# A transformer block on one core: the attention shift's transposes move from a DMA to TensorE, and the steps run in a loop

## The chip, the core and the metric

The kernel runs on one core of a Trainium2 chip. The metric is device time in microseconds from launch to end, the median of several runs. A core has TensorE (PE), which multiplies matrices out of SBUF into PSUM banks and shows weight loads as a row of their own (PEld); VectorE (DVE), ScalarE (ACT) and GpSimd (POOL) for elementwise work; and SyncE (SP), which here only issues DMAs. Each engine runs its own list of instructions in order, and they wait for one another by semaphores.

## The reference

The input x has 8 sequences of 1024 rows of 512 values, in f32. The block computes, cut to what matters:

```python
# attention with a sliding window of 256, 16 heads of 32; then a low-rank, ternary feed-forward part
q, k, v = (layernorm(x) @ W.T + b for W, b in ((Wq, bq), (Wk, bk), (Wv, bv)))
scores = einsum('bhnqd,bhnkd->bhnqk', q_blocks, k_window) / sqrt(32)      # own block and the one before
valid = (t <= s + 256) & (t >= s + 1) & (inside the sequence)
attn = softmax(where(valid, scores, -1e9)) ; o = (attn @ v_window) @ Wo.T + bo
x = x + layernorm(o)
y = layernorm(x)
h = bitlinear(y, w_fc) + gate * (y @ v.T @ fast_b.T @ u.T)                # hidden size 2048, rank 16
x = x + layernorm(bitlinear(relu(h) ** 2, w_proj))
```

`bitlinear` rounds the weights to -1, 0, 1 times a scale per row.

## The kernel before

After a preparation (weights loaded, split into f16 parts, ternary weights made and turned by PE; about 100 us), the rows are worked through in 32 steps of 256 rows, four steps to a sequence. Products that need f32 precision are made of three f16 products (high by high, high by low, low by high).

Five engines each run the same program of steps in their own version. A step has 32 slots (`SLOTS`), one for each combination of four head groups (`hg`, four heads each), two query tiles and four heads. In slot j PE computes the scores of one head and one tile of 128 queries into one of two PSUM banks, `S0` and `S1` by turns; DVE adds the mask and takes the row maximum; ACT, one slot later, takes the exponentials and their sums, and after a group's eighth slot the logarithm of the sums. The values need the exponentials with keys on the partitions, so the scores are computed a second time, transposed, into `Tb`, twelve slots later (`LAG_T`). So that `Tb` comes out normalized, the shift (maximum and log-sum of each query) is part of the matmul: it stands in partitions 96 to 127 of the query operand `QK3`, as a high and a low f16 part.

That shift is made per query (a partition each) and is wanted along the columns, so it must be turned. Before the change: POOL makes `parts` two slots after a group's last score (`LAG_PARTS`, `shift_parts`); SP one slot later issues a DMA transpose of it into `turned` (`LAG_SHIFT`, `turn_shift`); DVE five slots after the last score copies partitions 96 to 127 of `turned` to the four heads of the group in `QK3` (`LAG_PLACE`, `place_shift`); and PE waits for `shift_done` ahead of the group's first transposed score.

All other work of a step is hung into the slots by tables: a dictionary from slot to piece, shifted by whole steps through `due`. `STACK_SLOT` says when SP stacks the query and key parts of a group into `QK3` (12 DMAs from `qkp`), `X_SLOT` and `XR_SLOT` when it loads x, `A_SPLIT` and `B_SPLIT` when the layer norm's outputs are split (SP's transposes `xT` and `x2T` come two slots later). Within a slot the order of the lines in `body` decides. The lists of all 32 steps, with two steps ahead and three behind in which part of the work exists, are written out one after the other (`run_iterations`): there is no loop, and each number waited for is a constant.

Of the kernel before, what the change touches and what calls it, by code (L numbers as in the profile page):

```python
# [22 lines left out]
P = 128  # L23
# [36 lines left out]
STACK_SLOT = {21: 0, 29: 1, 37: 2, 44: 3}  # L60
X_SLOT = {28: 0}

XR_SLOT = {19: 0, 20: 1}
# [8 lines left out]
BEGIN, DRAIN = -2, 3  # L72
LAG_EXP, LAG_PARTS, LAG_SHIFT, LAG_PLACE = 1, 2, 3, 5
# [33 lines left out]
def run_iterations(eng, body):  # L107

    for t in range(BEGIN, NSTEP + DRAIN):
        body(Iteration(t, t % PER_SEQ))  # L110
# [54 lines left out]
def prepare(nc, A, W):  # L165

    with ExitStack() as ctx:
# [13 lines left out]
        idh = sb("idh", [P, P], F16)  # L181
# [80 lines left out]
        def _(g):  # L262
# [23 lines left out]
            g.tensor_copy(idh[:], idf[:])  # L286
# [67 lines left out]
        def _(pe):  # L354
            pe.wait_ge(s_pool, 3)
            for n, job in enumerate(jobs):
# [14 lines left out]
                elif job[0] == "t1":  # L371
                    _, n4, h = job
                    pe.wait_ge(s_hi_done, NW + n4 + 1)
                    for k in range(KD):
                        for mm in range(2):
                            m = 2 * h + mm
                            last = pe.transpose(bh[:, k * 256 + mm * P:k * 256 + mm * P + P],
                                                s_hi[n4 % NS][:, m * D + k * P:m * D + k * P + P], idh[:])
                elif job[0] == "t2":
                    _, c, h = job  # L380
                    pe.wait_ge(s_hi_done, NW + 4 + c + 1)
                    for m in range(8):
                        last = pe.transpose(bh[:, m * P:m * P + P],
                                            s_hi[c % NS][:, (8 * h + m) * P:(8 * h + m + 1) * P], idh[:])
# [6 lines left out]
                else:  # L391
                    _, w, c = job
                    pe.wait_ge(s_hi_done, w + 1)
                    for part, t in enumerate((s_hi, s_lo)):
                        for k in range(KD):
                            last = pe.transpose(bh[:, (part * KD + k) * P:(part * KD + k + 1) * P],
                                                t[w % NS][:, c * D + k * P:c * D + k * P + P], idh[:])
# [164 lines left out]
def steps(nc, A, W, out):  # L562

    with ExitStack() as ctx:
# [6 lines left out]
        def sem(name):  # L571
# [22 lines left out]
        turned = sb("turned", [P, TILES, P], F16)  # L594
# [19 lines left out]
        Ab, Cb = bank("Ab"), bank("Cb")  # L614
        names = """xa_in0 xa_in1 a_st a_mv a_ve a_rs a_xn a_xh a_xl xT_in0 xT_in1 x2T_in0 x2T_in1
            A_full A_free  qk_hi_done qk_lo_done stacked0 stacked1 stacked2 stacked3
            S_full S_done S_exp lse_done isum_done shift_cd shift_a shift_b parts_hi parts_done shift_in shift_done
# [21 lines left out]
        def _(sp):  # L639
# [27 lines left out]
            def turn_shift(t, hg):  # L667

                n = t * NGROUP + hg
                made, used = n + 1, n  # L670
                if not isinstance(t, int):
                    made, used = sp.to_reg(made), sp.to_reg(used)
                sp.wait_ge(W["consts"], 1)
                sp.wait_ge(M["parts_done"], made)
                need(sp, M["shift_done"], used)
                sp.dma_start(turned[:], parts[:].rearrange("p a n -> p (a n)"), transpose=True).then_inc(M["shift_in"], 16)

# [16 lines left out]
            def body(it):  # L694
                for s in range(SLOTS):
                    ok, t, p, j = lagged(it, s, LAG_SHIFT)
                    if ok and j % 8 == 7:
                        turn_shift(t, j // 8)
# [25 lines left out]
        def _(pe):  # L724
            def scores(t, p, j):
                hg, qc, r = block_of(j)
                h = hg * GROUP + r
                if qc == 0 and r == 0:

                    pe.wait_ge(M[f"stacked{hg}"], (t + 1) * 3 * GROUP * 16)  # L730
# [611 lines left out]
```

## Time and profile before

| | |
|---|---|
| median of 3 runs | 2378.68 us (2378.28 to 2381.59) |
| the profiled execution | 2378.28 us, span 2376.6 us |
| mean granted clock of TensorE | 0.976 |
| busy: PE, PEld, DVE, ACT, POOL | 2217.4, 1645.5, 1696.3, 1643.4, 1355.0 us |
| idle of ACT ahead of the transposed scores, waiting for PE | 413.7 us |
| idle of POOL waiting for ACT's log-sums | 258.4 us |

The span runs from the first to the last instruction. PE's matmuls are pipelined: a single one's duration (272 ns for 256 columns) holds the time through the array, and the distance between two starts is what it costs in a stream. An idle time stands with what ended it; on an engine that is not the bound it costs nothing.

### The profile page before, as it was taken

Reading aid. Unit: us, or ns where it says so; the run is one execution under the profiler, and the core shown is the slowest. Engines: PE = TensorE matmul, PEld = TensorE weight load, DVE = VectorE, ACT = ScalarE, POOL = GpSimd, SP = SyncE. Lnnn points to the kernel's source line nnn. Section 1 sums busy time; section 2 is a strip of 40 time slices with the busy share of each in tenths; the row PEclk is TensorE's granted clock in tenths of the full one; section 3 lists DMA queues with packets and bytes.
Section 4 is the critical chain, followed back from the end, with each engine's and each line's share of the span. In section 5 each row is a group of like instructions: output and inputs, shape, how many; then the busy total and the mean of one; then the engine's idle time right before and its main releaser. Section 6 shows DMA issues by size and latency. Waiting matters only on the chain.

```text
span 2376.6 us, 60643 instructions
## 1 busy us (share of the span) xinstructions
PE 2217.4 (93%) x20124; PEld 1645.5 (69%) x20124; DVE 1696.3 (71%) x4247; ACT 1643.4 (69%) x4613; POOL 1355.0 (57%) x2473
## 2 busy tenths in 40 slices
PE   3267899999999999999999999999999999999998
PEld 2244677777777777777777777777777777777665
DVE  7535677777777777777777777777777777777754
ACT  4326777677767777677766777677776777677762
POOL 2023566566656666666665666665665666655553
PEclk9588999999999999999999999999999999999999
DMA  6112223322223222222222232232222322232210
GB/s 224 27 44 69 59 62 72 76 70 61 63 69 72 60 68 73 73 62 71 60 66 69 66 74 63 71 71 62 63 64 74 73 70 60 73 67 53 59 30 27
DMA packets 323336, 159.90 MB, mean 67 GB/s; under 512 B 203456, under 2 KB 293568, under 8 KB 322512
## 3 DMA queue, kind: packets, MB, share of 16 engines
q1 hardware_dynamic: 323024, 156.03, 26.7%
q8 instruction: 161, 2.64, 0.5%
q14 instruction: 151, 1.24, 0.2%
HBM read 46.83 MB, written 16.78 MB: 27 GB/s over the span
## 4 chain that ended last, share of the span: by engine, by line
PE 82%; SPq 5%; DMA 3%; ACT 2%; DVE 2%; issue 1%; POOL 0%; POOLq 0%; ACTq 0%; DVEq 0%
PE Ab L781 19%; PE F L836 19%; PE F L863 15%; PE Cb L781 9%; PE Ob L771 7%; PE Tb L754 6%; PE S L740 5%; SPq L691 5%; PE F L848 3%; DMA x2T<-xs 2%; DMA xT<-xs 1%; ACT PT L924 1%; ACT Sm L910 0%; DVE lnst L1044 0%; DVE Sm L1027 0%
## 5 line engine op out<-in xcount | busy, mean ns | idle before, releaser
L924 ACT ACTIVATE PT<-Tb 128x384 f32<-128x384 f32 x896 | 438.8, 490 | 418.9 <-PE Tb L754 413.7
L910 ACT ACTIVATE Sm<-Sm,nmax 128x384 f32<-128x384 f32 (+2 forms) x1024 | 584.2, 571 | 129.7 <-DVE nmax L1027 126.1
L1027 DVE CUSTOM_DVE_ANT_0 Sm<-S,mask,scales 128x384 f32<-128x384 f32 (+2 forms) x1024 | 572.2, 563 | 120.6 <-PE S L740 109.9
L836 PE MATMUL F<-x2T,t 128*128 128x256 f16 x4096 | 489.1, 272 | 0.0
L863 PE MATMUL F<-t,r 128*128 128x512 f16 x2048 | 483.5, 379 | 0.7 <-DVE r L1129 0.7
L836 PEld LDWEIGHTS F<-x2T,t 128*128 128x128 f16 x4096 | 397.9, 98 | 52.2
L781 PE MATMUL Ab<-xT,w_attn 128*128 128x256 f16 x3072 | 384.5, 276 | 37.0 <-DMA xT<-xs 32.3
L781 PEld LDWEIGHTS Ab<-xT,w_attn 128*128 128x128 f16 x3072 | 294.0, 99 | 95.5 <-issue 49.3
L1239 POOL TENSOR_SCALAR_AFFINE_SELECT PT<-PT 128x256 f32<-128x256 f32 x512 | 260.8, 513 | 173.5 <-ACT PT L924 172.7
L863 PEld LDWEIGHTS F<-t,r 128*128 128x128 f16 x2048 | 195.5, 98 | 201.0 <-ACT r L974 4.6
L740 PE MATMUL S<-QK 96*128 96x384 f16 (+2 forms) x1280 | 315.4, 280 | 10.3 <-DVE nmax L1027 10.3
L1256 POOL TENSOR_TENSOR sq<-r 128x512 f32<-128x512 f32 x256 | 272.5, 1064 | 81.1 <-ACT r L974 79.3
L754 PE MATMUL Tb<-QK 128*128 128x256 f16 (+1 forms) x1792 | 295.5, 247 | 23.5 <-ACT PT L924 21.5
L1208 POOL TENSOR_TENSOR lnrs<-lnve,nhalf 128x1 f32<-128x1 f32 x256 | 166.7, 651 | 173.8 <-DVE lnve L1099 60.3
L1236 POOL TENSOR_SCALAR_AFFINE_SELECT PT<-PT 128x256 f32<-128x256 f32 x384 | 184.9, 482 | 134.0 <-ACT PT L924 132.1
L754 PEld LDWEIGHTS Tb<-QK 128*128 128x128 f16 x1792 | 170.8, 98 | 102.3 <-ACT PT L924 28.7
L1129 DVE TENSOR_TENSOR r<-sq,r 128x512 f16<-128x512 f32 x256 | 188.5, 737 | 57.1 <-POOL sq L1256 29.3
L974 ACT ACTIVATE r<-F,c 128x256 f32<-128x256 f32 x512 | 211.8, 467 | 15.8 <-PE F L848 13.9
L1244 POOL TENSOR_TENSOR qkp<-qk,qkp 128x512 f16<-128x512 f32 x128 | 159.3, 1245 | 72.6 <-DVE qkp L1076 72.6
L781 PE MATMUL Ab<-w_attn,xT 128*128 128x256 f16 x1536 | 189.2, 273 | 9.5 <-ACT qk L948 9.5
L910 ACT ACTIVATION_READ_ACCUMULATOR Sm<-Sm,nmax 128x1 f32 x1024 | 197.9, 193 | 0.0
L771 PE MATMUL Ob<-PT,V 128*32 128x128 f32 (+1 forms) x3584 | 194.1, 334 | 0.0
(158 smaller groups left out, 3007.7 us busy)
## 6 DMA issues: line engine op xcount, KB each, us to landing
QK<-qkp SPq DMA_DIRECT2D x1536, 32.0 KB, 1.9
xa<-in_x SPq DMA_DIRECT2D x64, 256.0 KB, 2.9
x<-in_x SPq DMA_DIRECT2D x64, 256.0 KB, 3.0
out<-yc SPq DMA_DIRECT2D x64, 256.0 KB, 2.2
stage<-in_w_fc SPq DMA_DIRECT2D x4, 1024.0 KB, 9.2
stage<-in_w_proj SPq DMA_DIRECT2D x4, 1024.0 KB, 5.8
turned<-parts SPq DMA_TRANSPOSE x128, 2.3
stage<-in_Wq SPq DMA_DIRECT2D x1, 1024.0 KB, 5.5
```

What stands on the lines that cost most here:

```text
L740: mm = pe.matmul(Sb[j % 2][:, place * P:(place + n) * P], Q3[0:ST, h, qc * P:(qc + 1) * P], K3[0:ST, h, slot * P:(slot + n) * P], start=Tr ...
L754: mm = pe.matmul(Tb[:, col:col + width], K3[:, h, ring + key:ring + key + P], Q3[:, h, q0:q0 + width], start=True, stop=True, skip_group_c ...
L771: mm = pe.matmul(Ob[r * HD:(r + 1) * HD, q0:q0 + width], V[:, c, h * HD:(h + 1) * HD], src[:, blk * P:blk * P + width], start=(first and k ...
L781: mm = pe.matmul(outp, a(pa, k), b(pb, k), start=(n == 0), stop=(n == 3 * KD - 1), skip_group_check=True)
L836: pe.matmul(Fb[b][:, half * STEP:(half + 1) * STEP], W["t1"][:, k, mc * P:(mc + 1) * P], x2T[:, part, k, :], start=(half == 0 and k == 0 a ...
L863: mm = pe.matmul(o[:, :], r2[:, part, m, i * P:(i + 1) * P], W["t2"][:, m, :], start=(m == 0 and part == 0), stop=(m == KH - 1 and part == 1),
L910: act.activation(blk, blk, ACT.Exp, bias=nmax[:, hg % 2, j % 8:j % 8 + 1], scale=-1.0, accum_out=sums[:, hg % 2, j % 8:j % 8 + 1]).then_in ...
L924: act.activation(PT[:, n % NPT].rearrange("p b n -> p (b n)"), Tb[:, 0:WIN], ACT.Exp, bias=1.0, scale=c_score).then_inc(M["T_exp"], 1)
L974: ins = act.activation(r32[:, b, half * STEP:(half + 1) * STEP], Fb[b][:, half * STEP:(half + 1) * STEP], ACT.Relu, scale=W["c1"][:, 2 * m ...
L1027: v.tensor_tensor_reduce(Sm[:, j % NSM, c0:WIN], Sb[j % 2][:, c0:WIN], W["mask"][:, c0:WIN], W["c"][:, 3:4], 3e38, ALU.add, ALU.min, nmax[ ...
L1239: g.affine_select(out=blk, in_=blk, compare_op=ALU.is_ge, fill=zero, base=0, pattern=[[0, 2], [1, P]], channel_multiplier=-1).then_inc(M[" ...
L1256: g.tensor_tensor(sq32[:, m % 2], r32[:, m % 2], r32[:, m % 2], ALU.mult).then_inc(M["r2_sq"], 1)
```

## The change

Four things.

1. The DMA transpose is gone. In its place PE makes two transposes by matmul per group (`shift_transposes`, weights the 32 columns of `parts`, the identity streaming), three slots after the group's last score and just ahead of that slot's scores, into 128 f32 columns of the same PSUM bank that the scores leave unused. They wait for `parts_done` and for the bank. `parts` shrinks to 32 columns a tile and gets two buffers.
2. DVE's `place_shift` reads that PSUM bank instead of `turned`, and comes four slots after the last score instead of five. The scores that use this bank next wait for `shift_done`.
3. The tables move: stacking one or two slots later, x loaded at slot 24 instead of 28, the residual's x at 16 and 17 instead of 19 and 20. In slot 22 the second `xT` transpose and the first group's stack now meet, and in slot 31 the `x2T` transpose and the second group's; the transposes come first in `body`.
4. Steps 5 to 28 are a loop of six passes over a body of four steps; the steps before and after are written out as they were. Inside the loop the numbers waited for are computed in registers. In the changed program's lists stand 317 register instructions for PE, 339 for ACT, 233 for DVE, 174 for POOL and 11 for SP, and one compare-and-branch each.

The diff (places that only rename the identity are left out):

```diff
@@ -57,10 +57,10 @@
 QK_POS, V_POS = (0, 1, 3, 5), (2, 4)
-STACK_SLOT = {21: 0, 29: 1, 37: 2, 44: 3}
-X_SLOT = {28: 0}
-
-XR_SLOT = {19: 0, 20: 1}
+STACK_SLOT = {22: 0, 31: 1, 38: 2, 45: 3}
+X_SLOT = {24: 0}
+
+XR_SLOT = {16: 0, 17: 1}
 WO_SLOT = {18: (0, 0), 19: (0, 1), 21: (1, 0), 23: (1, 1)}
@@ -69,8 +69,8 @@
 
-BEGIN, DRAIN = -2, 3
-LAG_EXP, LAG_PARTS, LAG_SHIFT, LAG_PLACE = 1, 2, 3, 5
+BEGIN, FIRST, DRAIN = -2, 5, 3
+LAG_EXP, LAG_PARTS, LAG_SHIFT, LAG_PLACE = 1, 2, 3, 4
 LAG_T, LAG_TEXP, LAG_MASK, LAG_PV, LAG_OT_HI, LAG_OT_LO = 12, 13, 14, 16, 17, 18
@@ -106,7 +106,13 @@
 
-    for t in range(BEGIN, NSTEP + DRAIN):
+    for t in range(BEGIN, FIRST):
+        body(Iteration(t, t % PER_SEQ))
+    n = (NSTEP - 3 - FIRST) // PER_SEQ
+    with eng.Fori(0, n, 1) as i:
+        for q in range(PER_SEQ):
+            body(Iteration(i * PER_SEQ + (FIRST + q), (FIRST + q) % PER_SEQ))
+    for t in range(FIRST + n * PER_SEQ, NSTEP + DRAIN):
         body(Iteration(t, t % PER_SEQ))
...
@@ -591,7 +596,6 @@
         parts = W["parts"]
-        turned = sb("turned", [P, TILES, P], F16)
         PT = sb("PT", [P, NPT, 3, P], F32)
@@ -612,9 +616,15 @@
         Ab, Cb = bank("Ab"), bank("Cb")
+        SHIFT = slice(2 * WIN, 2 * WIN + STEP)
+
+        def shift_rows(j):
+
+            return Sb[j % 2][:, :].bitcast(F16)[ST:P, SHIFT]
+
         names = """xa_in0 xa_in1 a_st a_mv a_ve a_rs a_xn a_xh a_xl xT_in0 xT_in1 x2T_in0 x2T_in1
             A_full A_free  qk_hi_done qk_lo_done stacked0 stacked1 stacked2 stacked3
-            S_full S_done S_exp lse_done isum_done shift_cd shift_a shift_b parts_hi parts_done shift_in shift_done
+            S_full S_done S_exp lse_done isum_done shift_cd shift_a shift_b parts_hi parts_done shift_full shift_done
             T_full T_exp T_masked PV_done OT_hi OT_lo
@@ -663,17 +673,6 @@
                              xs[:].rearrange("p a d -> p (a d)"), transpose=True).then_inc(M[f"x2T_in{i}"], 16)
-
-            def turn_shift(t, hg):
-
-                n = t * NGROUP + hg
-                made, used = n + 1, n
-                if not isinstance(t, int):
-                    made, used = sp.to_reg(made), sp.to_reg(used)
-                sp.wait_ge(W["consts"], 1)
-                sp.wait_ge(M["parts_done"], made)
-                need(sp, M["shift_done"], used)
-                sp.dma_start(turned[:], parts[:].rearrange("p a n -> p (a n)"), transpose=True).then_inc(M["shift_in"], 16)
 
@@ -693,9 +692,6 @@
                 for s in range(SLOTS):
-                    ok, t, p, j = lagged(it, s, LAG_SHIFT)
-                    if ok and j % 8 == 7:
-                        turn_shift(t, j // 8)
                     for t, p, _ in due(it, X_SLOT, s, 0, 3):
@@ -728,6 +724,9 @@
                     pe.wait_ge(M[f"stacked{hg}"], (t + 1) * 3 * GROUP * 16)
+                if (j - 2 - LAG_SHIFT) % 8 == 7:
+
+                    need(pe, M["shift_done"], t * NGROUP + (j - 2 - LAG_SHIFT) // 8 + 1)
                 need(pe, M["S_done"], t * SLOTS + j - 1)
@@ -741,6 +740,18 @@
                 mm.then_inc(M["S_full"], 1)
+
+            def shift_transposes(t, hg, s, live):
+
+                pe.wait_ge(M["parts_done"], t * NGROUP + hg + 1)
+                if live is not None:
+                    need(pe, M["S_done"], live * SLOTS + s - 1)
+                else:
+                    pe.wait_ge(M["S_done"], NSTEP * SLOTS)
+                rows = shift_rows(s)
+                for qc in range(TILES):
+                    mm = pe.transpose(rows[:, qc * P:(qc + 1) * P], parts[:, hg % 2, qc, :], W["idh"][:])
+                mm.then_inc(M["shift_full"], 1)
 
@@ -868,6 +879,9 @@
                 for s in range(SLOTS):
+                    ok, t, p, j = lagged(it, s, LAG_SHIFT)
+                    if ok and j % 8 == 7:
+                        shift_transposes(t, j // 8, s, it.t if it.has(0) else None)
                     if it.has(0):
@@ -1028,11 +1042,11 @@
 
-            def place_shift(t, p, hg):
-
-                v.wait_ge(M["shift_in"], (t * NGROUP + hg + 1) * 16)
+            def place_shift(t, p, hg, s):
+
+                v.wait_ge(M["shift_full"], t * NGROUP + hg + 1)
                 need(v, M["T_full"], tiles_through(t - 1, (p - 1) % PER_SEQ, hg))
-                rows = turned[ST:P].rearrange("p (o a) n -> p o (a n)", o=1).to_broadcast([P - ST, GROUP, STEP])
+                rows = shift_rows(s).rearrange("p (o n) -> p o n", o=1).to_broadcast([P - ST, GROUP, STEP])
                 v.tensor_copy(QK3[ST:P, hg * GROUP:(hg + 1) * GROUP, 0, :], rows).then_inc(M["shift_done"], 1)
@@ -1149,7 +1163,7 @@
                     if ok and j % 8 == 7:
-                        place_shift(t, p, j // 8)
+                        place_shift(t, p, j // 8, s - LAG_PLACE + LAG_SHIFT)
                     for t, p, (i, half) in due(it, V_SLOT, s, 1, 2):
@@ -1222,10 +1236,10 @@
                 g.wait_ge(M["shift_b"], n + 1)
-                need(g, M["shift_in"], n * 16)
-                g.tensor_tensor(parts[:, :, ST:ST + GROUP], shift[:], scale, ALU.mult).then_inc(M["parts_hi"], 1)
+                need(g, M["shift_full"], n - 1)
+                g.tensor_tensor(parts[:, hg % 2, :, 0:GROUP], shift[:], scale, ALU.mult).then_inc(M["parts_hi"], 1)
                 g.wait_ge(M["parts_hi"], n + 1)
-                g.tensor_tensor(parts[:, :, ST + GROUP:ST + 2 * GROUP], shift_u[:], parts[:, :, ST:ST + GROUP],
+                g.tensor_tensor(parts[:, hg % 2, :, GROUP:2 * GROUP], shift_u[:], parts[:, hg % 2, :, 0:GROUP],
                                 ALU.subtract).then_inc(M["parts_done"], 1)
@@ -1307,12 +1321,13 @@
             "mask": sb("mask", [P, WIN], F32),
+            "idh": sb("idh", [P, P], F16),
             "nhalf": sb("nhalf", [P, 1], F32), "zsel": sb("zsel", [P, 2], F32),
             "ksel": sb("ksel", [P, GROUP], F32),
-            "parts": sb("parts", [P, TILES, P], F16),
+            "parts": sb("parts", [P, 2, TILES, HD], F16),
             "consts": ctx.enter_context(nc.semaphore("consts_ready")),
```

PE's list at the start of step 5, in the first head group, before. `Ab`, `F` and `S` are PSUM banks of the projections, the feed-forward part and the scores, `Tb` the transposed scores:

```order
L781 MATMUL Ab<-xT,w_attn 128x256 x12
L754 MATMUL Tb<-QK 128x256 [waits T_exp]
L754 MATMUL Tb<-QK 128x128
L740 MATMUL S<-QK 128x384 [waits S_done]
L863 MATMUL F<-t,r 128x512 x8
L754 MATMUL Tb<-QK 128x256 [waits T_exp]
```

And the same place of the changed program, now in the loop:

```order
L792 MATMUL Ab<-xT,w_attn 128x256 x12
L81 REGISTER_ALU
L765 MATMUL Tb<-QK 128x256 [waits T_exp]
L765 MATMUL Tb<-QK 128x128
L746 REGISTER_ALU
L81 REGISTER_ALU [waits parts_done]
L753 MATMUL S<-idh,parts 32x128 [waits S_done]
L753 MATMUL S<-idh,parts 32x128
L739 MATMUL S<-QK 128x384 [waits S_done]
L874 MATMUL F<-t,r 128x512 x8
```

Two matmuls with 32-column weights and a wait for POOL's `parts_done` stand between full-width matmuls, and register instructions ahead of the waits.

SP's list in the start, before, from the load of x for the second step. `QK<-qkp` are the stack's DMAs:

```order
L643 DMA xa<-in_x 128x512 [waits a_xl] x2
L653 DMA_TRANSPOSE xT<-xs 128x8x128 [waits A_full,a_xl,consts_ready]
L691 DMA QK<-qkp 32x2x256 [waits qk_lo_done,qk_hi_done]
L691 DMA QK<-qkp 32x2x256
L691 DMA QK<-qkp 32x512
...
L653 DMA_TRANSPOSE xT<-xs 128x8x128 [waits A_full,a_xl,consts_ready]
L643 DMA xa<-in_x 128x512 [waits a_xl] x2
```

And of the changed program:

```order
L653 DMA xa<-in_x 128x512 [waits a_xl] x2
L663 DMA_TRANSPOSE xT<-xs 128x8x128 [waits A_full,a_xl,consts_ready] x2
L690 DMA QK<-qkp 32x2x256 [waits qk_lo_done,qk_hi_done]
L690 DMA QK<-qkp 32x2x256
L690 DMA QK<-qkp 32x512
...
L653 DMA xa<-in_x 128x512 [waits a_xl] x2
```

The second xT transpose has moved ahead of the twelve DMAs of the stack.

## Rows read from the trace of the kernel before

**Rows 1.** The page: span, and busy time with its share.
```profile
span 2376.6 us, 60643 instructions
...
PE 2217.4 (93%) x20124; PEld 1645.5 (69%) x20124; DVE 1696.3 (71%) x4247; ACT 1643.4 (69%) x4613; POOL 1355.0 (57%) x2473
```

**Rows 2.** Busy time by stretch; stretch, length, busy of each, clock, DMA.
```profile
core 0: us, PE busy (x) PEld busy (x) DVE busy (x) ACT busy (x) POOL busy (x), PEclk, DMA share, GB/s
45.00:45.60 0.60, 0.57 (x10) 0.57 (x11) 0.60 (x2) 0.00 (x0) 0.00 (x0) 1.00 0.78 96
93.00:95.00 2.00, 1.09 (x4) 0.72 (x4) 1.86 (x7) 0.00 (x0) 0.00 (x0) 0.50 0.00 0
160.00:260.00 100.00, 70.89 (x610) 48.73 (x607) 62.56 (x192) 65.00 (x209) 40.96 (x103) 0.90 0.28 68
960.00:1260.00 300.00, 298.47 (x2757) 225.72 (x2756) 221.46 (x562) 219.43 (x631) 186.31 (x334) 1.00 0.28 68
```

**Rows 3.** Waits of PE, 360 to 2160 us: in total, times, longest.
```profile
PE Ab L781 <- ACT qk L948: 4.2, 7, 0.8
PE Tb L754 <- ACT PT L924: 1.5, 3, 0.7
```

**Rows 4.** DMA issues: KB each, us from issue to landing.
```profile
QK<-qkp SPq DMA_DIRECT2D x1536, 32.0 KB, 1.9
...
turned<-parts SPq DMA_TRANSPOSE x128, 2.3
```

**Rows 5.** Timeline of PE in the preparation: start, us, instruction.
```profile
45.27 0.39 PE L396 MATMUL pp<-idh,s_lo 128*128 128x128 f16 x4
45.49 0.39 PE L396 MATMUL pp<-idh,s_hi 128*128 128x128 f16 x4
```

**Rows 6.** Timeline of PE around S and Ob; last, the f32 transposes' group.
```profile
1199.88 0.33 PE L740 MATMUL S<-QK 96*128 96x384 f16 x1
1200.04 0.38 PE L863 MATMUL F<-t,r 128*128 128x512 f16 x1
...
1205.63 0.33 PE L740 MATMUL S<-QK 96*128 96x384 f16 x1
1205.89 0.86 PE L771 MATMUL Ob<-PT,V 128*32 128x256 f32 x16
...
1206.47 0.28 PE L771 MATMUL Ob<-PT,V 128*32 128x128 f32 x2
1206.68 0.28 PE L781 MATMUL Ab<-xT,w_attn 128*128 128x256 f16 x1
...
L369 PE MATMUL pp<-idf,s2c 128*128 128x128 f32 x4 | 1.1, 428 | 11.0 <-DVE s2c L546 11.0
```

**Rows 7.** Timeline of POOL and PE where a group's parts are made.
```profile
1211.29 0.20 POOL L1228 TENSOR_TENSOR parts<-shift_u,parts 128x8 f16<-128x8 f32 x1
...
1211.65 0.22 PE L740 MATMUL S<-QK 96*128 96x128 f16 x1
```

**Rows 8.** DVE's placing copy: ns shortest, middle, longest; first and last.
```profile
L1036 DVE COPY QK<-turned x128: 423/821/1427, 171.3 to 2288.6; 32x1024 f16<-32x1024 f16 x128
```

**Rows 9.** Timeline around the xT and x2T transposes of the start.
```profile
143.45 0.69 DVE L1064 TENSOR_TENSOR xs<-xa,xs 128x512 f16<-128x512 f32 x1 [2.56 <-ACT xs L939]
148.90 1.26 SPq L653 DMA_TRANSPOSE xT<-xs  x1
152.12 4.16 PE L781 MATMUL Ab<-xT,w_attn 128*128 128x256 f16 x24 [12.56 <-DMA xT<-xs]
...
193.30 2.72 PE L781 MATMUL Ab<-xT,w_attn 128*128 128x256 f16 x12 [2.80 <-DMA xT<-xs]
...
250.63 0.69 DVE L1110 TENSOR_TENSOR xs<-yb,xs 128x512 f16<-128x512 f32 x1 [0.70 <-ACT xs L958]
255.84 2.08 SPq L664 DMA_TRANSPOSE x2T<-xs  x1
260.98 0.50 PE L754 MATMUL Tb<-QK 128*128 128x256 f16 x2 [4.01 <-ACT PT L924]
```

More of the change, by code:

```diff
@@ L180, in prepare @@
         idb = sb("idb", [P, P], BF16)
-        idh = sb("idh", [P, P], F16)
         idf = sb("idf", [P, P], F32)
@@ L285, in _ @@
             g.wait_ge(s_pool, 2)
-            g.tensor_copy(idh[:], idf[:])
+            g.tensor_copy(W["idh"][:], idf[:])
             g.tensor_copy(idb[:], idf[:]).then_inc(s_pool, 1)
@@ L377, in _ @@
                             last = pe.transpose(bh[:, k * 256 + mm * P:k * 256 + mm * P + P],
-                                                s_hi[n4 % NS][:, m * D + k * P:m * D + k * P + P], idh[:])
+                                                s_hi[n4 % NS][:, m * D + k * P:m * D + k * P + P], W["idh"][:])
                 elif job[0] == "t2":
@@ L383, in _ @@
                         last = pe.transpose(bh[:, m * P:m * P + P],
-                                            s_hi[c % NS][:, (8 * h + m) * P:(8 * h + m + 1) * P], idh[:])
+                                            s_hi[c % NS][:, (8 * h + m) * P:(8 * h + m + 1) * P], W["idh"][:])
                 elif job[0] == "u":
@@ L396, in _ @@
                             last = pe.transpose(bh[:, (part * KD + k) * P:(part * KD + k + 1) * P],
-                                                t[w % NS][:, c * D + k * P:c * D + k * P + P], idh[:])
+                                                t[w % NS][:, c * D + k * P:c * D + k * P + P], W["idh"][:])
                 last.then_inc(s_pt, 1)
```

## The prediction

> **What bounds the kernel now.** I read the page first. The span is 2376.6 us and PE is busy for 2217.4 us of it [rows 1]. Busy time alone does not say that PE sets the time, so I asked for busy time by stretch: from 960 to 1260 us PE is busy 298.47 of 300 us at a granted clock of 1.00, while DVE has 221, ACT 219 and POOL 186 us [rows 2]. The waits of PE from 360 to 2160 us come to 4.2 + 1.5 = 5.7 us in 1800 us [rows 3]. So three quarters of the span is one unbroken stream of matmuls. There a nanosecond added to PE's stream is a nanosecond of the result, and a wait taken off SP, DVE or POOL is worth at most a part of those 5.7 us. The start is different: from 160 to 260 us PE is busy 70.89 of 100 us at a clock of 0.90 [rows 2]. Only there can a better order of other engines' work pay.
>
> **The change, part by part.** The sum is made against the profiled execution, 2378.28 us (1.7 us more than its span), 0.4 us under the median of the three runs, 2378.68 us.
>
> **1. The transposes on PE.** Each of 128 head groups (32 steps by 4) loses one DMA transpose, 2.3 us from issue to landing [rows 4], and PE gets two 128-column f16 matmuls with 32-column weights instead. In the long stretch nothing on PE waits for the DMA, so its removal gives nothing there. The price has two pieces. The streaming: four 128-column f16 transposes started at 45.27 us and the next four at 45.49 us, at full clock [rows 2], so 0.22 / 4 = 55 ns each [rows 5]; two are 0.11 us. The change of array shape: the kernel has one other work with 32-column weights, the Ob products, between full-width ones. A 384-column S matmul followed by full-width work gives way after 1200.04 - 1199.88 = 0.16 us; before Ob it takes 1205.89 - 1205.63 = 0.26 us, so entering costs 0.10 us. At the other end the last Ob matmul starts at 1206.47 and the full-width one after it at 1206.68, 0.21 us later; its own 128 f32 columns need 0.11 us (four f32 transposes of that width took 1.1 us, of which the last one's 0.43 is its whole duration, so they start (1.1 - 0.43) / 3 = 0.22 us apart, at the half clock of that place [rows 2]), so leaving costs 0.10 us [rows 6]. One group of two transposes then costs 0.11 + 0.10 + 0.10 = 0.31 us. Bounds: 0.11 us if the penalty belongs to f32 or to the four-way split and not to 32-column weights (128 x 0.11 = 14 us); 0.41 us if both transposes pay a penalty of 0.10 once more (52 us). I take 0.31 because Ob is the only row with that weight width. Some 6 of the 128 groups fall where PE has gaps anyway: 122 x 0.31 = **+38 us**.
>
> The Trainium skill, "TensorE: Matmul & The Clock Gate", Part 4, says a PE transpose takes about 275 ns within a kernel. The transposes at 45 us agree as durations, but they start every 55 ns; by the page's figure taken as a cost the term would be 256 x 0.275 = 70 us, by the row it is 38.
>
> **2. The new waits around it.** PE now waits for parts_done ahead of the transposes, three slots after a group's last score, with S, all later matmuls and so every engine behind it. In the place I looked at, POOL's last step of it starts at 1211.29 and takes 0.20 us, and the S matmul of that slot starts at 1211.65 [rows 7]: it is in time by 0.16 us. That is thin, and such groups come again every four steps, but PE is slowed and POOL is not, so I count 0 (up to 0.1 us x 128 = 13 us). DVE's placing copy now reads PSUM and goes one slot earlier; it took 423 to 1427 ns, 821 in the middle [rows 8], and PE's S two slots later now waits for it. A copy of 1024 columns without any speed-up is bounded by the slowest of these, 1.43 us: 128 x (1.43 - 0.82) = 78 us more on DVE, which has 79 us idle in each 300; hidden. If this cover were gone, each excess tenth would cost PE 13 us.
>
> **3. The loop.** Steps 5 to 28 become six passes of a body of four steps. Each engine takes five backward jumps, and the numbers waited for are computed in registers: 317 register instructions on PE in the changed program, some 79 a step. Neither is in this trace. Backward jump: below, nothing, since PE has a queue of waiting matmuls; it cannot gain, as PE has no gap to lose. Above: the code must come in again from memory while all engines stand. The nearest rows are transfers of 32 KB and less, which land 1.9 to 2.3 us after their issue [rows 4]; a stall of that length on each of two engines that wait for each other is 4.6 us, say 5. I take 2 us of PE: 5 x 2 = **+10 us** (0 to 25). Register instructions: below, nothing. Above: PE now gets through 2757 matmuls and as many weight loads in 300 us, 54 ns an instruction [rows 2]; if that were already the sequencer's own pace, 79 x 0.054 x 24 = 102 us. Since matmuls of different width follow at different distances (0.055 against 0.16 us [rows 5, 6]), the array and not the sequencer sets the pace; I take 0.
>
> The Trainium skill, "Runtime: NRT & Kernel Launch", Instruction fetch mechanics, warns that a taken branch to code outside the resident pages stalls until a DMA has brought it, and that kernels are therefore better unrolled. By it the jump term is not 0; no row of this run has such a jump.
>
> **4. The tables.** In the unrolled start SP's list changes: the second tile's xT transpose and later the x2T one go ahead of a stack of 12 DMAs instead of behind it. The data were ready at 143.45 + 0.69 = 144.14 us and the transpose started at 148.90, and PE went on at 152.12; the x2T transpose was ready at 250.63 + 0.69 = 251.32, started at 255.84, and PE then shows 4.01 us of idle; the third such place has 2.80 us of PE idle for xT at 193.30 [rows 9]. Most that this can give: 4.8 + 2.8 + 4.0 = 11.6 us. Against it: the stack now starts after 144.14 instead of before it and the first scores need it, and in this part PE runs close behind the others, so the new wait for parts costs it some tenths in each of about ten groups. I take half, **-6 us** (-12 to 0). Loading x four slots and the residual three slots earlier, and stacking one or two later, is counted at nothing: the scores of a group come some ten slots after its stack, and no row of the long stretch has PE waiting for a stack [rows 3]. After the last step PE runs out of other work and its transposes lie in the path, against 2.3 us of DMA taken off it: I count the two as equal, 0.
>
> Sum: 2378.3 + 38 + 10 - 6 = 2420.3; I say **2420 us**, 1.8% slower.
>
> **The rivals.** (a) *The shape change is free.* For it: the S matmul, whose operands fill only 96 rows, follows a full one and is followed by one at no extra distance, so not every change of shape costs; and Ob is f32. Against it: the extra 0.10 us on both sides of Ob. Then 14 instead of 38 us: 2396 us. (b) *The loop is the main cost.* For it: five places where all engines stop, and PE's clock may fall to half after each; against it: PE's queue and a quarter of idle time on the rest. With 5 us and another 1.7 us at half clock (3.4 us at half speed) for each jump, 5 x 6.7 = 34 instead of 10: 2444 us; with some of the register bound, up to 2520. (c) *Faster, by the start.* If the shape change is free (+14), jumps and registers cost nothing, all three of SP's waits vanish (-11.6) and PE, no longer stopped, keeps the full clock from 160 to 260 us, where 0.90 means 20 us at half speed and so up to 10 us lost: 2378.3 + 14 - 11.6 - 10 = 2371 us. It decides only where the transposes and jumps together cost under 11.6 + 10 - 5 = 17 us. Against it: all four must hold, and PE in that part waits for DVE and ACT more than for SP. (d) *The change does not do what it says*, the removed DMA was holding SP and SP was holding PE: 5.7 us is all that could come of it, so it cannot carry a result.
>
> **How the numbers follow.** Forecast 0.56, (a) 0.24, (b) 0.14, (c) 0.06. The range runs from between (a) and no loop cost, 14 + 0 - 6 on top of 2378.3 = 2386, rounded up to 2388, to just past (b): 2388 to 2450. A measurement of this kernel can tell about 0.2%, 5 us, from no change. Faster by more than that: 0.04; within: 0.05 (the low side of (a) and the rest of (c)); slower: 0.91.
>
> **What would show it.** Step 1: rows of the new transposes with starts 55 ns apart, the first weight load about 0.25 us after the start of a preceding S-sized matmul, the next full-width load 0.15 us after the second transpose; busy PE still near 100% in the middle, with four steps longer by 16 x 0.31 = 5 us. Step 2: no PE wait for parts or for the copy. Step 3: five gaps on PE, one in each four steps, of about 2 us, and none elsewhere. Step 4: the start shorter by about 6 us up to the first full-clock stretch. I am wrong if PE's middle is no longer full (then the sequencer, POOL or DVE is the bound), or if the transposes start without the extra 0.10 us on each side.

## The result, and the profile after

The changed kernel takes 2435.07 us (median of 4 runs, 2431.91 to 2437.59) against 2379.16 us of the kernel before (median of 4): a ratio of 1.0232, with an interval of 1.0215 to 1.025. That is 56 us slower. The forecast was 2420 us, in a range of 2388 to 2450. The profiled execution's span is 57.5 us longer.

The page of the kernel after, to be read against [rows 1]; the last two lines are queues, with transfers and MB:

```profile
span 2434.1 us, 67684 instructions
...
PE 2267.9 (93%) x20380; PEld 1658.4 (68%) x20380; DVE 1694.7 (70%) x4247; ACT 1651.1 (68%) x4613; POOL 1329.8 (55%) x2473
...
q8 instruction: 179, 2.93, 0.5%
q14 instruction: 229, 1.87, 0.3%
```

PE has 50.5 us more of busy time, for 256 new matmuls, and DVE no more than before although its copy now reads PSUM. So most of the time went into PE's own stream. Busy time by stretch, after, with the columns of [rows 2]:

```profile
160.00:260.00 100.00, 75.07 (x645) 50.46 (x645) 63.80 (x194) 67.04 (x211) 41.77 (x105) 0.90 0.27 63
960.00:1260.00 300.00, 296.81 (x2708) 218.49 (x2699) 216.99 (x551) 211.61 (x607) 173.67 (x325) 0.99 0.27 61
1018.00:1021.00 3.00, 0.34 (x4) 0.08 (x1) 0.55 (x3) 0.00 (x0) 0.00 (x0) 1.00 0.43 50
1021.00:1025.00 4.00, 4.00 (x14) 1.71 (x15) 2.41 (x7) 1.55 (x6) 2.69 (x8) 0.57 0.22 53
```

The middle is still full of PE work, but it has a hole: in the 3 us ahead of 1021 all five engines nearly stand, and in the 4 us behind it PE's clock is at 0.57. The waits of PE from 430 to 2060 us, after:

```profile
PE S L739 <- issue: 14.4, 5, 3.7
PE F L874 <- issue: 2.5, 15, 0.2
PE F L874 <- ACT r L988: 0.5, 3, 0.2
```

Five idle times, one per jump of the loop, at 739.7, 1020.9, 1301.3, 1581.7 and 1861.8 us; fifteen small ones ahead of the second feed-forward product. The waits for ACT of [rows 3] have gone. PE and its neighbours around the second of the five, after:

```profile
1020.93 0.33 PE L739 MATMUL S<-QK 96*128 96x384 f16 x1 [2.67 <-issue]
1021.10 3.28 PE L874 MATMUL F<-t,r 128*128 128x512 f16 x8
1021.82 0.51 ACT L924 ACTIVATE Sm<-Sm,nmax 128x256 f32<-128x256 f32 x1 [3.97 <-issue]
1021.91 1.16 POOL L1258 TENSOR_TENSOR qkp<-qk,qkp 128x512 f16<-128x512 f32 x1 [4.62 <-issue]
1022.25 0.69 DVE L1058 BATCH_NORM_STATS2 lnst<-yc 128x6 f32<-128x512 f32 x1 [3.70 <-issue]
...
1026.15 0.33 PE L765 MATMUL Tb<-QK 128*128 128x256 f16 x2
1026.41 0.29 PE L753 MATMUL S<-idh,parts 128*32 128x128 f16 x2
1026.62 0.34 PE L739 MATMUL S<-QK 96*128 96x384 f16 x1
1026.80 1.89 PE L874 MATMUL F<-t,r 128*128 128x512 f16 x8
```

No engine waits for another here ("issue"): each stands for 2.7 to 4.6 us for its own list. Eight F matmuls then take 3.28 us, where at full clock they take 1.89. The last four rows are the transposes at full clock. From the pair of `Tb` matmuls to the first transpose it is 0.26 us, of which the pair's first takes 0.11: 0.15 us for a 128-column matmul that needs 0.055. From the first transpose to S it is 0.21 us for two.

The start, after, against the first three rows of [rows 9]:

```profile
143.05 0.69 DVE L1078 TENSOR_TENSOR xs<-xa,xs 128x512 f16<-128x512 f32 x1 [2.57 <-ACT xs L953]
143.80 1.23 SPq L663 DMA_TRANSPOSE xT<-xs  x1
145.13 5.81 SPq L690 DMA_DIRECT2D QK<-qkp  x8
146.98 3.36 PE L792 MATMUL Ab<-xT,w_attn 128*128 128x256 f16 x15 [7.84 <-DMA xT<-xs]
```

The transpose is issued 0.06 us after its data instead of 4.8 us, and PE goes on 5.1 us earlier. The first score comes 3.7 us earlier: this part of the change helps.

### The profile page after: what moved, and what is told of

Read it like the earlier page. It is cut to its first block, busy times and chain, and to the rows that moved or that the text cites. A ratio compares the mean times of both kernels' runs of the same rounds, so it can differ in the third digit from the quotient of the medians.

```text
span 2434.1 us, 67684 instructions
## 1 busy us (share of the span) xinstructions
PE 2267.9 (93%) x20380; PEld 1658.4 (68%) x20380; DVE 1694.7 (70%) x4247; ACT 1651.1 (68%) x4613; POOL 1329.8 (55%) x2473
## 4 chain that ended last, share of the span: by engine, by line
PE 85%; DVE 3%; issue 3%; SPq 2%; ACT 1%; DMA 1%; POOL 1%; DVEq 0%; POOLq 0%; ACTq 0%
PE Ab L792 19%; PE F L847 18%; PE F L874 17%; PE Cb L792 9%; PE Ob L782 7%; PE S L739 6%; PE Tb L765 6%; PE F L859 3%; SPq L690 2%; PE S L753 1%; DVE Sm L1041 1%; DVE lnst L1058 0%; ACT Sm L924 0%; DMA QK<-qkp 0%; DMA xT<-xs 0%
## 5 line engine op out<-in xcount | busy, mean ns | idle before, releaser
L874 PE MATMUL F<-t,r 128*128 128x512 f16 x2048 | 490.7, 384 | 3.8 <-issue 2.5
L1253 POOL TENSOR_SCALAR_AFFINE_SELECT PT<-PT 128x256 f32<-128x256 f32 x512 | 260.7, 514 | 187.2 <-ACT PT L938 185.7
L765 PE MATMUL Tb<-QK 128*128 128x256 f16 (+1 forms) x1792 | 296.0, 247 | 14.1 <-ACT PT L938 14.1
L1143 DVE TENSOR_TENSOR r<-sq,r 128x512 f16<-128x512 f32 x256 | 220.9, 863 | 52.6 <-POOL sq L1270 30.2
L1250 POOL TENSOR_SCALAR_AFFINE_SELECT PT<-PT 128x256 f32<-128x256 f32 x384 | 170.2, 443 | 153.6 <-ACT PT L938 152.0
L1258 POOL TENSOR_TENSOR qkp<-qk,qkp 128x512 f16<-128x512 f32 x128 | 148.3, 1159 | 115.2 <-DVE qkp L1090 93.2
```

The lines of the kernel that those rows point to most:

```text
L765: mm = pe.matmul(Tb[:, col:col + width], K3[:, h, ring + key:ring + key + P], Q3[:, h, q0:q0 + width], start=True, stop=True, skip_group_c ...
L874: mm = pe.matmul(o[:, :], r2[:, part, m, i * P:(i + 1) * P], W["t2"][:, m, :], start=(m == 0 and part == 0), stop=(m == KH - 1 and part == 1),
L1143: v.tensor_tensor(lo, sq32[:, m % 2], hi, ALU.subtract).then_inc(M["r2_lo"], 1)
L1253: g.affine_select(out=blk, in_=blk, compare_op=ALU.is_ge, fill=zero, base=0, pattern=[[0, 2], [1, P]], channel_multiplier=-1).then_inc(M[" ...
```

## The experiments

Times are medians. Where "stages" are named, they are differences of a profile to the one before in four parts: up to the first score (158.5 us), the first five steps (to 457.5), steps 5 to 28 (to 2085.2), and the rest. The changed kernel is -3.7, +6.0, +51.5 and +3.7 us by these.

### 1. No loop, and two passes instead of six

```diff
-    for t in range(BEGIN, FIRST):
-        body(Iteration(t, t % PER_SEQ))
...
-    with eng.Fori(0, n, 1) as i:
...
+    for t in range(BEGIN, NSTEP + DRAIN):
         body(Iteration(t, t % PER_SEQ))
```

> The changed kernel with its 32 steps written out as before: no loop, constants in the waits. Theory (the profile of after shows five PE gaps of 2.83 to 3.85 us at the passes' ends, 15.3 us, each followed by 3.4 us or more at half clock, some 1.2 us each): 2435 - 15 - 6 - 2 for the register instructions = 2412 us, i.e. 33 us over before. Rival (the gaps are refilled work, PE would have waited there for DVE and ACT anyway): at most 5 us come back, 2430 us.

Measured 2409.72 us, ratio 1.0128 (1.0111 to 1.0145), near the 2412 of the theory. The loop costs 2435.1 - 2409.7 = 25.4 us, and the rest of the change 30.0. Its stages are -2.6, +6.3, +22.2 and +6.4.

```diff
-    n = (NSTEP - 3 - FIRST) // PER_SEQ
+    n, size = 2, 3 * PER_SEQ
     with eng.Fori(0, n, 1) as i:
-        for q in range(PER_SEQ):
+        for q in range(size):
```

> The changed kernel with two passes over 12 steps instead of six over 4: the same 24 steps with the same register instructions, but one backward jump instead of five. If the jumps are the cost, 4 x 4.3 us go: 2418 us. If it is the register instructions ahead of the waits, nothing goes: 2435 us.

Measured 2420.36 us, 1.0173 (1.0156 to 1.019). Four jumps fewer give 14.7 us, so the loop's cost is mostly counted in jumps. What is left over the unrolled version is 10.6 us, with a single gap of 2.6 us, behind which the clock stayed at 1.00. Some 8 us of it are therefore not PE's gap. The code with registers is the likely cause: four steps in the loop without a jump in them take 275.8 to 277.0 us, four unrolled steps 274.9 to 275.2.

### 2. The loop alone, on the kernel before

```diff
+    for t in range(BEGIN, FIRST):
+        body(Iteration(t, t % PER_SEQ))
+    n = (NSTEP - 3 - FIRST) // PER_SEQ
+    with eng.Fori(0, n, 1) as i:
```

> The kernel before (DMA transposes, its own tables) with nothing but the loop of six passes over steps 5 to 28. If jumps and register instructions add to PE's stream and do not depend on the rest of the change, it costs what it cost after against e1_no_loop, 25 us: 2405 us. Rival (the loop costs so much only because PE has also the transposes and their waits): under 15 us, 2394 us or less.

Measured 2400.75 us, 1.0095 (1.0078 to 1.0112): +22.5 us against 2378.22 in the same job, for 25.4 in the changed kernel; the rival's 15 and less fell. Most of the loop's loss needs neither the transposes on PE nor the tables.

### 3. Whose jump holds PE

Two mixed versions of the changed kernel: PE's list written out while the others loop, and the reverse.

```diff
+def run_unrolled(eng, body):
+    for t in range(BEGIN, NSTEP + DRAIN):
+        body(Iteration(t, t % PER_SEQ))
...
-            run_iterations(pe, body)
+            run_unrolled(pe, body)
```

> The changed kernel, with TensorE's list written out for all 24 steps of the middle and the other engines still in the loop of 6 passes. Theory (what the end of a pass costs is TensorE's own jump back: a gap of 2.8 to 3.9 us and then half clock): about 2410 to 2414, the time of the version in which nobody loops (2409.7). Rival (TensorE waits at a jump for results that ScalarE, VectorE and GpSimd bring late, since they jump too and stand 3.7 to 4.6 us each): 2428 to 2435, as the changed kernel.

Measured 2423.82 us, 1.0193 (1.0177 to 1.0208).

> The changed kernel, with only TensorE in the loop of 6 passes and the lists of the other engines written out. Theory (TensorE's own jump is the cost): 2428 to 2435, as the changed kernel (2435). Rival (the other engines' jumps are the cost): 2410 to 2415.

Measured 2429.89 us, 1.0212 (1.0196 to 1.0228).

The first text missed with both of its values. The time of the second lies within its theory's range, but the first run shows that PE's jump is not the whole cost. Over the unrolled 2409.7, the others' loops alone cost 14.1 us, PE's alone 20.2, and all of them 25.4: the two overlap. The instruction queues of the page say who fetches. With PE's list written out:

```profile
q8 instruction: 164, 2.69, 0.5%
q14 instruction: 228, 1.87, 0.3%
```

With PE alone in the loop:

```profile
q8 instruction: 179, 2.93, 0.5%
q14 instruction: 149, 1.22, 0.2%
```

The unrolled version has 164 on q8 and 149 on q14. So PE's loop adds 15 transfers on q8 and the other engines' loops 79 on q14, although the looped lists hold the code of four steps where the unrolled ones hold 24. The code of the body is therefore loaded anew in each pass. Not all of the additional transfers belong to the jumps: the version with two passes and one jump has 173 and 192, so its four jumps fewer save 6 and 37, about 1.5 and 9 each, and the rest goes with the code with registers. In the trace of the changed kernel a transfer of q8 starts within 0.3 us of the beginning of each of PE's five gaps. At the second it runs from 1018.08 to 1019.01 us and the gap from 1018.26 to 1020.93; four transfers of q14 start in it. The Trainium skill, "Runtime: NRT & Kernel Launch", Instruction fetch mechanics, says that a taken branch to code outside the pages held stalls until a DMA has brought it; these counts and the gaps of 2.7 us and more agree.

The timeline with PE written out, at the same jump; in brackets the idle time before an instruction:

```profile
1016.65 0.51 ACT L930 ACTIVATE Sm<-Sm,nmax 128x256 f32<-128x256 f32 x1 [2.78 <-issue]
...
1018.60 0.34 PE L771 MATMUL Tb<-QK 128*128 128x256 f16 x2 [0.79 <-ACT PT L944]
...
1019.80 0.28 PE L759 MATMUL S<-idh,parts 128*32 128x128 f16 x2 [0.86 <-POOL parts L1248]
```

ACT, late from its own jump, passes the delay on: PE waits 0.79 us for its exponentials and 0.86 for POOL's parts, and the clock stays at 1.00. With PE alone in the loop:

```profile
1018.00 0.33 PE L745 MATMUL S<-QK 96*128 96x384 f16 x1 [2.27 <-issue]
...
1018.17 3.48 PE L880 MATMUL F<-t,r 128*128 128x512 f16 x8
...
1021.95 0.49 ACT L944 ACTIVATE PT<-Tb 128x384 f32<-128x384 f32 x1 [4.95 <-PE Tb L771]
```

PE stands 2.3 us for its own list and runs at half clock after it.

### 4. The order of waits in the loop

The small idle times ahead of `F` stand between the start of the last low-rank matmul (`F<-z,u_T`) and that of the second feed-forward product: 0.44 us, where unrolled it is 0.20. Of each 0.11 is what the first of the two matmuls needs itself, so 0.33 and 0.09 are left. They come where three waits with register values stand in a row, the one that is satisfied last in front. This version puts it last.

```diff
                 o = Fb[i]
-                if q == 0:
-                    pe.wait_ge(M[f"F_free{i}"], t * NF + 4)
...
                     pe.wait_ge(M["r2_hi"], pairs)
+                if q == 0:
+                    pe.wait_ge(M[f"F_free{i}"], t * NF + 4)
```

> The changed kernel, loop and all, with PE's three waits ahead of the second feed-forward product in another order: the one for F_free, which is the last to be met, now comes last instead of first. In the profile of after PE stands 0.33 us there in each step of the loop, against 0.09 us without a loop. If that is the two waits that follow the late one, about 0.2 us a step go: 24 x 0.2 = 5 us, 2430 us. If it is the register instruction itself, nothing goes: 2435 us.

Measured 2433.61 us, 1.0228 (1.021 to 1.0245). In the profile the 0.33 us fell to 0.14 and the 2.5 us of idle time were gone. In the time, 1.5 us less is within what the runs differ by. The local reading holds; its worth is not shown.

### 5. What the transposes cost: 128-column weights, and twice as many

Both on the unrolled version. In the first, `parts` has 128 columns a tile again, so that the transposes use the full width (and has one buffer, not two).

```diff
-            return Sb[j % 2][:, :].bitcast(F16)[ST:P, SHIFT]
+            return Sb[j % 2][:, :].bitcast(F16)[:, SHIFT]
...
-                    mm = pe.transpose(rows[:, qc * P:(qc + 1) * P], parts[:, hg % 2, qc, :], W["idh"][:])
+                    mm = pe.transpose(rows[:, qc * P:(qc + 1) * P], parts[:, qc, :], W["idh"][:])
```

> e1_no_loop with full-width weights in the transposes: parts is 128 columns wide again, the shift in columns 96 to 127, one buffer instead of two, and the transposes write all 128 partitions. Same number of matmuls and streamed columns. If the 32-column shape costs 0.2 us for each group, 128 x 0.2 = 25 us go and 2 x 0.056 us a group remain: 2387 us. Rival (the 0.31 us of a group are waits for POOL's parts or the bank): nothing goes, 2412 us.

Measured 2388.98 us, 1.0042 (1.0025 to 1.0059), as expected; stages -2.7, +6.4, +3.7 and +3.4. In the long stretch 22.2 - 3.7 = 18.5 us of what the transposes cost are for their narrow weights, not for their work. PE, full width:

```profile
1199.65 0.33 PE L759 MATMUL Tb<-QK 128*128 128x256 f16 x2
1199.81 0.28 PE L747 MATMUL S<-idh,parts 128*128 128x128 f16 x2
1199.93 0.33 PE L733 MATMUL S<-QK 96*128 96x384 f16 x1
1200.09 0.59 PE L868 MATMUL F<-t,r 128*128 128x512 f16 x2
```

The pair of transposes is over in 0.12 us and enters without a pause: 0.16 us after the `Tb` pair's start, where the narrow ones needed 0.26.

The second makes each transpose twice (the result is the same, the work is double):

```diff
-                for qc in range(TILES):
+                for qc in (0, 1, 0, 1):
```

> e1_no_loop with each of the two transposes of a group made twice in a row (same result). If the shape is paid once a block on entering and leaving and each transpose only streams, 0.06 to 0.07 us each: 128 x 2 x 0.065 = 17 us more than e1, 2429 us. If each 32-column transpose pays for itself (0.155 us), 40 us more: 2452 us.

Measured 2421.03 us, 1.0178 (1.0161 to 1.0195), +11.3 us for 256 more transposes, nearer to the 17 of the theory than to the 40 of the rival, and below both. Its stages are -3.3, +7.2, +34.0 and +3.6. In the long stretch, where PE is hardly ever idle, 192 more transposes cost 34.0 - 22.2 = 11.8 us, 61 ns each, which is the distance of their starts. The penalty of the width is paid on the way in and out, not per transpose:

```profile
1213.77 0.33 PE L759 MATMUL Tb<-QK 128*128 128x256 f16 x2
1214.03 0.40 PE L747 MATMUL S<-idh,parts 128*32 128x128 f16 x4
1214.36 0.34 PE L733 MATMUL S<-QK 96*128 96x384 f16 x1
```

Still 0.26 us into the first one; four take 0.33 us, where two took 0.21.

### 6. The tables alone, and the change without them

```diff
-STACK_SLOT = {21: 0, 29: 1, 37: 2, 44: 3}
-X_SLOT = {28: 0}
+STACK_SLOT = {22: 0, 31: 1, 38: 2, 45: 3}
+X_SLOT = {24: 0}
...
-XR_SLOT = {19: 0, 20: 1}
+XR_SLOT = {16: 0, 17: 1}
```

> The kernel before with nothing but the new slots for stacking, x and the residual's x. The first score of after comes 3.7 us earlier than before's and the later start gives nothing more, so about 4 us faster: 2375.5 us. Rival (the forecast's upper bound, all three waits of PE at the start go): 11.6 us faster, 2368 us. Rival (the turned shift still in SP's list eats it up): no change, 2379.5 us.

Measured 2413.33 us, 1.0148 (1.0131 to 1.0165), 35.1 us over the kernel before in the same job (2378.22): every expectation missed. Its stages are -3.6, +11.6, +21.6 and +4.7. Waits of this kernel from 460 to 2100 us:

```profile
DVE QK L1036 <- DMA turned<-parts: 41.7, 30, 4.4
PE S L740 <- DVE nmax L1027: 17.3, 14, 2.2
PE Tb L754 <- DVE QK L1036: 2.2, 5, 0.8
```

Its timeline of SP, POOL, DVE and PE in one such place:

```profile
1221.60 8.77 SPq L691 DMA_DIRECT2D QK<-qkp  x12
1226.22 0.20 POOL L1228 TENSOR_TENSOR parts<-shift_u,parts 128x8 f16<-128x8 f32 x1
1230.49 1.19 SPq L676 DMA_TRANSPOSE turned<-parts  x1
1232.84 0.87 DVE L1036 COPY QK<-turned 32x1024 f16<-32x1024 f16 x1 [0.39 <-DMA turned<-parts]
1233.76 0.34 PE L754 MATMUL Tb<-QK 128*128 128x128 f16 x2 [0.79 <-DVE QK L1036]
```

POOL has the parts at 1226.42, but SP is in the middle of a stack of twelve DMAs that now stands ahead of the turn, and issues it at 1230.49, 4.1 us late. In [rows 7] the parts end at 1211.49, and the turn there, before, is issued 0.07 us later:

```profile
1211.56 1.17 SPq L676 DMA_TRANSPOSE turned<-parts  x1
```

The lateness goes through DVE's copy and row maxima (`nmax`) to PE, and by PE's idle time to all. Which of the three moved tables it takes was not tested one by one; in the place shown it is the stack's. The same tables with the transposes on PE:

> e1_no_loop with the old slots for stacking, x and the residual's x. If the tables are worth the same 4 us with the transposes on PE: 2413.5 us. If they were needed for the transposes in the long stretch (new waits on PE there without them): 2420 us or more.

Measured 2408.7 us, 1.0124 (1.0107 to 1.0141), 1.0 us from the version with the new tables. Its stages are +0.7, +0.9, +25.3 and +5.8: the new tables win 3.3 us at the first score and 3.1 in the long stretch, and lose 5.4 in the first five steps. Both texts missed: the tables are worth nothing in the sum, and without them no new wait of weight appears. Where the 5.4 us go can be read right behind the first score, after:

```profile
163.70 0.43 DVE L1090 CAST qkp<-qk 128x512 f16<-128x512 f32 x1 [6.71 <-DMA QK<-qkp]
164.46 0.39 PE L739 MATMUL S<-QK 96*128 96x256 f16 x1 [5.50 <-DVE nmax L1041]
```

SP issues the stack after the transpose now, from 145.13 us instead of 140.98. DVE may write `qkp` only when the stack's DMAs have read it; its cast waits 6.71 us, its row maxima come late, and PE stands 5.50 us for them. The unrolled version has the same two waits; with the old tables the longest wait of PE for `nmax` up to 460 us is 1.5 us.

### 7. The kernel before with divided stacks

If the transfers of x wait behind whole stacks, and the turn of the shift must not, the stack can be cut in two and nothing else changed: SP issues heads 0 and 1 where the stack stood, and heads 2 and 3 of the first group one slot and of the second group two slots later, behind the xT and x2T transposes. In the third and fourth group both halves stay in their slot, one after the other, so only two of the four stacks are really divided.

```diff
 STACK_SLOT = {21: 0, 29: 1, 37: 2, 44: 3}
+STACK_REST = {22: 0, 31: 1, 37: 2, 44: 3}
...
-            def stack(t, p, hg):
+            def stack(t, p, hg, heads):
...
-                for r in range(GROUP):
+                for r in heads:
...
-                        stack(t, p, hg)
+                        stack(t, p, hg, (0, 1))
+                    for t, p, hg in due(it, STACK_REST, s, 0, 1):
+                        stack(t, p, hg, (2, 3))
```

> The kernel before, with one thing changed: the twelve DMAs of each stack are issued in two turns of SP's list, heads 0 and 1 where the stack stood, heads 2 and 3 at the next group of columns, so that SP can issue the transposing DMAs of x (fragment 22) and of x2 (fragment 31) between them and its turn of the shift is not late. Theory (the kernel before loses time because these two transposes are issued behind whole stacks: some 4 us at the first score, some 5 us of waits behind the x2 load in the long stretch): the first score comes some 3.7 us earlier, the waits of TensorE for ScalarE in the long stretch (4.2 + 1.5 us) go, and the time is 2370 to 2374. Rival 1 (the gain of the long stretch in the changed kernel came from the transposes' own spacing, not from the transfers): only the start is won, 2375 to 2377. Rival 2 (a transposing DMA among stack halves is served as late as behind a whole one): 2378 to 2381, no change.

Measured 2364.14 us (5 runs, 2362.4 to 2366.22), ratio 0.994 (0.9926 to 0.9953): 14.9 us faster than the kernel before and 71 faster than the changed one, better than any expectation. Stages -4.3, -4.2, -7.0 and -0.5; four steps take 270.11 us each time, where they took 270.8 to 272.0 before. Its busy time by stretch:

```profile
960.00:1260.00 300.00, 300.00 (x2744) 224.52 (x2743) 225.04 (x574) 219.88 (x633) 188.21 (x332) 1.00 0.29 70
```

Its timeline at the start:

```profile
141.89 0.69 DVE L1067 TENSOR_TENSOR xs<-xa,xs 128x512 f16<-128x512 f32 x1 [2.56 <-ACT xs L942]
143.51 1.25 SPq L654 DMA_TRANSPOSE xT<-xs  x1
144.86 3.81 SPq L692 DMA_DIRECT2D QK<-qkp  x6
146.71 3.57 PE L784 MATMUL Ab<-xT,w_attn 128*128 128x256 f16 x16 [8.71 <-DMA xT<-xs]
```

PE is busy for all of the 300 us. The transpose is issued at 143.51 with six DMAs of the stack still to come, against 148.90 in [rows 9], and the two idle times of 2.80 and 4.01 us of [rows 9] are gone.

## Why the prediction came out as it did

**The total.** Direction and range were right, and the likeliest value was 15 us low, nearly all of it in the loop. Without the loop the forecast adds up to +32 and the measurement is +30.0, but that agreement is luck: a term for the transposes that was too high, a gain in the start that did not last and a gain in the long stretch that was not foreseen cancel. By its own steps:

**Step 1, the transposes (predicted +38).** The size per group, 0.31 us, was right: the trace has 0.15 + 0.06 + 0.15 less 0.055 for what a 128-column matmul needs before them anyway, 0.31 us. The pace of four steps says the same: 274.91 us unrolled against 270.11 in experiment 7, both with no wait of PE in the long stretch, is 4.80 us for 16 groups, 0.30 each. Taking `Ob`, the only row with 32-column weights, was the right choice; rival (a), a free change of shape, fell with experiment 5, where full width gave its price, and took 20.7 us off. The figure of 275 ns (the Trainium skill, "TensorE: Matmul & The Clock Gate", Part 4) agrees with a transpose's duration, 0.28 us in the rows, and not with its cost: they start 0.055 to 0.066 us apart. The number of groups that lie beside other work was too small. Narrow or full width makes no difference in the first five steps (+6.3 and +6.4), so there 20 groups, and not 6, pay no penalty of width. The term is then nearer to the 96 x 0.31 = 29.9 us of the long stretch than to 38.

**Step 2, the waits (predicted 0).** Right in the long stretch, where no PE wait for parts shows. Not in the start and at the end, where PE waits for parts 4.7 us in eight places and 1.3 us in two. From 155 to 460 us, after:

```profile
PE S L753 <- POOL parts L1242: 4.7, 8, 1.1
```

The copy on DVE, after, with the columns of [rows 8]:

```profile
L1050 DVE COPY QK<-S x128: 696/697/699, 173.3 to 2344.0; 32x1024 f16<-32x1024 f16 x128
```

It takes 697 ns each time, less than the 821 of [rows 8], and holds PE's weight loads for 0.5 us in all.

**Step 3, the loop (predicted +10, the term that failed).** It costs 25.4 us, just past the upper end of 25. Two things were under-sized. The gap was put at 2 us and is 14.4 / 5 = 2.9. The half clock was left to rival (b): the clock is 0.75, 0.83, 0.82, 0.84 and 0.87 in the 10 us or so behind each jump, a loss of 8.8 us in all. With 2.5 us ahead of `F` these make 25.7. PE's queue of waiting matmuls, which was to soften the jump, does not hide it, since its own list is what is missing. How the 25.4 us divide between jumps and register code stays open: the trace gives 23.2 and 2.5, the version with two passes some 18 and 7. Rival (b) had the mechanism right, and 34 us was too much. Register instructions at 0 were wrong by some 2 to 8 us.

**Step 4, the tables (predicted -6).** The place was right: PE goes on 5.1 us earlier at the start. The sum was not: the late stack, named as a reason against and covered by halving, takes the gain of the first score back within the next steps, and old against new tables, beside transposes on PE, differ by 1 us. And "its removal gives nothing" was too simple. The DMA transpose cost PE nothing where it stood, but it fixed the order of SP's list: with it, the new tables cost 35 us. So items 1 and 3 of the change belong together, which a sum of separate terms can't show.

**What was not foreseen.** The long stretch gained some 7 us. At 0.31 us for 96 groups the unrolled version should be 29.9 us longer there and is 22.2; with full width 96 x 0.112 = 10.8 and it is 3.7. The 5.7 us of waits in [rows 3] were read as the most that SP could bring, and as unlikely. Experiment 7 takes 7.0 us off in the same stretch by moving DMAs alone, so this gain is most likely of the transfers. Which share is owed to the removed DMA and which to the moved ones is not settled: with the old tables 4.6 us of it remain.

The budget by stages of the profile: -3.7 at the first score; +6.0 in the first five steps; in the long stretch 96 x 0.31 = 29.9 for the transposes, 51.5 - 22.2 = 29.3 for the loop and -7.7 for the transfers, 51.5; and +3.7 at the end. The 6.0 are not the width of 20 groups' transposes, though 20 x 0.31 = 6.2 would fit: full width has +6.4 there and narrow width with the old tables +0.9, so they come with the new tables. At the end, too, full width has +3.4. That the loop shows 29.3 there and 25.4 in the time is because the unrolled version is 1.1 us later at the first score and 2.7 us longer at the end; why its end is longer was not found.

Experiment 7 also corrects the first part of the prediction. PE was busy for 298.47 of 300 us, and the 0.5% and the start that this left looked too small to matter; they held 14.9 us. The missing 1.53 us in 300 are 8 us in the 1628 us of the long stretch, more than the 5.7 us of listed waits that the prediction took for the most.

## What to carry to other kernels

Where PE's stream is full, price a moved piece by what it adds between matmuls: the width of the weights here cost more than the work itself, and unused columns were cheaper than a narrow tile. A loop over a long body costs its jumps on every engine, and the clock behind them; look for idle times put to "issue" that stand on all engines at once. On a queue that issues many small DMAs, ask of each transfer what stands ahead of it in program order, and cut long runs so that urgent ones can go between: moving table entries cost 35 us here, and dividing two of four runs won 15.

## What the runs showed of the hardware

- A pair of f16 matmuls with 32-column weights between full-width ones costs 0.31 us, with 128-column weights 0.11; inside a run of narrow ones the extra is paid once, at each end, and one more narrow one costs 61 ns.
- At the end of a loop's pass PE stood 2.7 to 3.7 us and the other engines 2.8 to 4.7 with all engines looping, and PE 2.3 to 2.7 us when it looped alone. A transfer of PE's instruction queue starts within 0.3 us of the beginning of each gap of the changed kernel. After such a gap PE mostly ran 3.4 us and more at half clock, but not each time: behind the one gap of 2.6 us of the two-pass version, and behind one of 3.7 us in experiment 4, it stayed at 1.00.
- Three waits with values in registers, the late one first, add 0.24 us to the distance of two matmuls that is 0.20 us unrolled; with the late one last 0.05.
- The same DVE copy (1024 f16 columns) took 696 to 699 ns out of PSUM and 423 to 1427 ns out of SBUF.
